# Attention in a four-layer kernel: the second head's shares turned in 32x32 blocks by VectorE and carried by DMAs, and one of four shares evened by ScalarE

## The chip, the cores and the metric

The kernel runs on one core of a Trainium2 chip. The metric is the device time of one execution in microseconds, as the median of several runs. One profiled execution gives the trace from which all rows below are taken. The core has TensorE (PE, with its weight loads as PEld), VectorE (DVE), ScalarE (ACT), GpSimd (POOL) and SyncE (SP), which issues most of the transfers.

## The reference

Four layers run one after the other over x of 16 sequences x 512 tokens x 128: a state-space layer, a layer of 8 experts, attention, and a layer of 48 experts that choose their tokens. Only attention is touched by the change:

```python
def _L1_attn_ref(x, gamma, w_qkv, w_out):          # DIM 128, HEADS 16, DIM_HEAD 64
    xn = rms_norm(x, gamma)
    qkv = xn @ w_qkv
    qkv = qkv.reshape(b, n, 3, HEADS, DIM_HEAD)
    qkv = jnp.transpose(qkv, (2, 0, 3, 1, 4))
    q, k, v = (qkv[0], qkv[1], qkv[2])
    q = q * scale
    sim = jnp.einsum('bhid,bhjd->bhij', q, k)
    attn = jax.nn.softmax(sim, axis=-1)
    out = jnp.einsum('bhij,bhjd->bhid', attn, v)
    out = jnp.transpose(out, (0, 2, 1, 3)).reshape(b, n, DIM_INNER)
    return out @ w_out
```

All of it is float32. The softmax runs over rows of 512 keys; its results are called shares below.

## The kernel before

The program is a fixed list of instructions for each engine, with semaphores between them; nothing is scheduled by a planner. `attention` writes the attention stage. It goes over the 16 sequences (`i`), and in each over 32 **units** (`g`). A unit is one tile of 128 query rows (`t = g % 4`) of one pair of heads (`j = g // 4`, `NPAIR = 8`). So four units in a row share their q, k and v, and are called a block here. Units go two by two: an even and the odd one behind it.

What a unit goes through, with buffers and lines of the profile:

- `score` (TensorE, L1357): the rows of q times k, for both heads, into `s_ps` (two units deep).
- `maxes` (VectorE, L1195): the negated maximum of each row, for both heads in one reduction of 1024.
- `exps` (ScalarE, L1079): the exponentials of one head with their sum, so two per unit, into `probs` (four units deep).
- `invert` (VectorE, L1200): the reciprocal of the two sums, into `inv`.
- `even` (GpSimd, L1043): each head's 128x512 shares times its reciprocal, in place, two per unit.
- `turn` (TensorE, L1369): eight transposes of 128x128 (two heads, four key tiles) against the identity, into `pt_ps`.
- `turn_half` (ScalarE L1086 for the first head, VectorE L1205 for the second): the copies out of `pt_ps` into `probs_t`.
- `weigh` (TensorE, L1381): v (stationary) times the turned shares, eight products, summed over the key tiles in `o_ps`. After a block, ScalarE copies `o_ps` out (`o_copy`, L1092).

TensorE's order is written out by hand in its `sequence`. At an even g: the scores of g + 2 and g + 3, the turn of g, other work (`misc`), the weighing of g - 2 and g - 1. At an odd g: the turn of g, and `misc`. `misc` makes the projections of the next blocks in one shared bank, `m_ps`: k at g % 4 == 0 (L1337), v at g % 4 == 1 (L1343), q at g % 4 == 3 (L1332); VectorE copies each out (L1186, L1191, L1182). At fixed steps of a sequence it also holds the work of the sequence before and of the next: the output projection at `AT_PROJECT` (L1390, 64 records), the turning of the normed rows at `AT_ROW_FLIP` (L1397, copied by ScalarE, L1096), the logits at `AT_LOGITS` (L1403), and the turning of the next sequence's normed x at `AT_FLIP = 26` (L1326, copied by ScalarE, L1075).

VectorE's order at an even g: the maxima of g + 2 and g + 3, its copy of the turned g, then k's copy where it is due; at an odd g: the reciprocals of g + 1 and g + 2, its copy of the turned g, then v's or q's copy. The residual (L1209), the rows' statistics (L1141, L1148) and norm (L1221), the keys (L1241 to L1255) and the next sequence's norm (up to L1175) are put behind these at steps `AT_PROJECT`, `AT_ROW_STATS`, `AT_ROW_NORM`, `AT_KEYS` and `AT_NORM`. GpSimd evens unit g + 2 at step g, and takes two small powers (`root`, `length`). SP's queue has in this stage only the stores of x and of the normed rows, two transfers in a sequence, each behind its wait.

In the fourth layer, which the change does not touch, GpSimd's L1652 and VectorE's L1847 are two instructions that lie beside each other in time. In the first layer SP spreads rows over the partitions (L283).

## Time and profile before

| | us |
|---|---|
| median of 3 runs (lowest, highest) | 3731.76 (3730.63, 3734.12) |
| the profiled execution | 3731.61 |
| its span, first to last instruction | 3728.9 |
| TensorE busy in the span | 3272.0 (88%) |
| VectorE busy | 2697.9 (72%) |
| ScalarE busy | 2176.1 (58%) |
| GpSimd busy | 2761.1 (74%) |

The profile cuts the span into 40 slices of 93 us. Attention fills slices 13 to 34, from about 1205 to 3217 us. Busy shares are means over stages with different limits, so the stage is read by itself. A matmul's end is modelled and matmuls are pipelined; what a step takes is read from one step's start to the next step's start. Idle time of an engine counts only where it is the one that the others wait for.

### The profile page before, as it was taken

The numbers are of one execution on the slowest core, as the hardware profiler recorded it, in microseconds if no ns is written. First come the engines' busy times: TensorE is split into PE (matmuls) and PEld (weight loads), VectorE is DVE, ScalarE is ACT, GpSimd is POOL, SyncE is SP. The second block draws the span as 40 slices with busy tenths as digits, with TensorE's granted clock in tenths as the row PEclk, the third lists the DMA queues.
The fourth block names the chain that finished last, engine by engine and source line by source line (L and its number), as shares of the span: only waits on it lengthen the run. The fifth ranks groups of instructions, "written<-read, shape, count | busy, mean of one in ns | idle before, by whom it ended". The sixth has DMA issues, their size and how long they took to land. (4 is left out here: it accounts for less than half of the span.)

```text
span 3728.9 us, 68217 instructions
## 1 busy us (share of the span) xinstructions
PE 3272.0 (88%) x25409; PEld 2291.9 (61%) x25409; DVE 2697.9 (72%) x4195; ACT 2176.1 (58%) x4229; POOL 2761.1 (74%) x1790
## 2 busy tenths in 40 slices
PE   3788888888887999999999999999999999647775
PEld 1344444434434778778877877888778778534553
DVE  4999999999993766776677667666766676696541
ACT  5788888888872555555555555555555555104443
POOL 3777787777772978887888788878887887306776
PEclk8999999999998999999999999999999999888887
DMA  4001001001000000000000000000000000103444
GB/s 128 29 29 34 33 24 38 30 24 39 29 23 18 1 7 7 2 7 7 7 2 7 7 7 1 7 7 7 2 7 7 5 3 7 38 1 70 86 91 71
DMA packets 75448, 88.71 MB, mean 24 GB/s; under 512 B 17568, under 2 KB 56224, under 8 KB 75040
## 3 DMA queue, kind: packets, MB, share of 16 engines
q1 hardware_dynamic: 56736, 69.93, 6.1%
q0 software_dynamic: 18432, 14.95, 2.9%
q8 instruction: 187, 3.06, 0.3%
q14 instruction: 93, 0.76, 0.1%
HBM read 68.34 MB, written 16.52 MB: 23 GB/s over the span
## 5 line engine op out<-in xcount | busy, mean ns | idle before, releaser
L1043 POOL TENSOR_SCALAR b_probs<-b_probs,b_inv 128x512 f32<-128x512 f32 x1024 | 1585.8, 1566 | 364.7 <-DVE b_inv L1200 363.0
L1079 ACT ACTIVATE b_probs<-b_s_ps,b_neg_max 128x512 f32<-128x512 f32 x1024 | 695.4, 694 | 649.4 <-DVE b_neg_max L1195 649.4
L341 POOL TENSOR_TENSOR choice_place<-a_h,a_c_row 128x1024 f32<-128x1024 f32 x256 | 545.8, 2134 | 233.9 <-DVE a_h L688 228.8
L1195 DVE TENSOR_REDUCE b_neg_max<-b_s_ps 128x2 f32<-128x1024 f32 x512 | 602.2, 1217 | 68.0 <-PE b_s_ps L1357 67.9
L783 PE MATMUL a_y_ps<-choice_place,a_ident_f 128*128 128x512 f32 x1024 | 512.8, 624 | 106.6 <-POOL choice_place L341 94.4
L688 DVE TENSOR_TENSOR_SCAN a_h<-key_home,a_drive 128x1024 f32<-128x1024 f32 x256 | 584.6, 2283 | 25.3
L1369 PE MATMUL b_pt_ps<-attention_ident,b_probs 128*128 128x128 f32 x4096 | 558.6, 279 | 13.1 <-POOL b_probs L1043 12.7
L1369 PEld LDWEIGHTS b_pt_ps<-attention_ident,b_probs 128*128 128x128 f32 x4096 | 438.5, 141 | 146.8 <-issue 102.9
L1357 PE MATMUL b_s_ps<-b_k_t,b_q_t 64*128 64x256 f32 x4096 | 513.7, 390 | 1.9 <-ACT b_probs L1079 1.9
L1381 PEld LDWEIGHTS b_o_ps<-b_probs_t,b_v 128*64 128x64 f32 x8192 | 441.9, 137 | 114.9 <-ACT b_probs_t L1086 72.8
L1381 PE MATMUL b_o_ps<-b_probs_t,b_v 128*64 128x128 f32 x8192 | 503.8, 276 | 0.0
L1205 DVE COPY b_probs_t<-b_pt_ps 128x512 f32<-128x512 f32 x512 | 351.3, 686 | 166.7 <-PE b_pt_ps L1369 162.6
L1086 ACT ACTIVATE b_probs_t<-b_pt_ps 128x512 f32<-128x512 f32 x512 | 304.5, 595 | 281.4 <-PE b_pt_ps L1369 277.8
L1357 PEld LDWEIGHTS b_s_ps<-b_k_t,b_q_t 64*128 64x128 f32 x4096 | 375.9, 187 | 149.5 <-issue 86.4
L783 PEld LDWEIGHTS a_y_ps<-choice_place,a_ident_f 128*128 128x128 f32 x1024 | 184.5, 194 | 299.6 <-POOL choice_place L341 146.2
L681 DVE TENSOR_TENSOR a_drive<-a_du,a_b_ps 128x1024 f32<-128x1024 f32 x256 | 314.2, 1227 | 45.7 <-PE a_b_ps L776 18.3
L1200 DVE RECIPROCAL b_inv<-b_sums 128x2 f32<-128x2 f32 x512 | 86.4, 171 | 236.6 <-ACT b_probs L1079 236.4
L1629 POOL DMA_INDIRECT c_xg<-token_rows,c_slot_token x96 | 107.1, 1115 | 161.3 <-DVE c_slot_token L1929 132.4
L482 ACT ACTIVATE key_home<-a_delta,a_a_neg 128x512 f32<-128x512 bf16 x256 | 183.3, 716 | 69.0 <-DVE a_h L688 61.1
L1079 ACT ACTIVATION_READ_ACCUMULATOR b_probs<-b_s_ps,b_neg_max 128x1 f32 x1024 | 215.4, 210 | 0.0
L1647 POOL DMA_INDIRECT out<-c_yw,c_slot_token x96 | 164.8, 1717 | 53.3 <-issue 26.1
L483 ACT ACTIVATE key_home<-a_delta,a_a_neg 128x511 f32<-128x511 bf16 x256 | 181.0, 707 | 0.0
(226 smaller groups left out, 4525.9 us busy)
## 6 DMA issues: line engine op xcount, KB each, us to landing
a_c_row<-a_c_rows SPq DMA_DIRECT2D x64, 512.0 KB, 3.7
c_w<-in_e_w SPq DMA_DIRECT2D x48, 256.0 KB
out<-x_all SPq DMA_DIRECT2D x16, 256.0 KB, 2.3
token_rows<-b_xl SPq DMA_DIRECT2D x16, 256.0 KB, 2.3
c_w<-in_e_w SPq DMA_DIRECT2D x48, 64.0 KB
token_rows<-x_all SPq DMA_DIRECT2D x1, 1536.0 KB, 11.5
c_xg<-token_rows,c_slot_token POOLq DMA_INDIRECT x96, 2.7
out<-c_yw,c_slot_token POOLq DMA_INDIRECT x96
```

What stands on the lines that cost most here:

```text
L341: pool.tensor_tensor(hc[:, n % 2, :, :], h[:, n % 4, :, :], c_row[:, n, :].unsqueeze(1).to_broadcast([P, 2, SEQ]), ALU.mult).then_inc(hc_m ...
L681: dve.tensor_tensor(drive[:, :, :], du[:, par, :, :], b_ps[:, :].unsqueeze(1).to_broadcast([P, 2, SEQ]), ALU.mult).then_inc(drove, 1)
L688: dve.tensor_tensor_scan(h[:, n % 4, :, :].rearrange("p a b -> p (a b)"), decay[:, n % 4, :, :].rearrange("p a b -> p (a b)"), drive[:, :, ...
L783: ins = pe.matmul(y_ps[:, k, :], ident_f[:, :], hc[:, n % 2, k, :], start=n == 0, stop=n == NST - 1)
L1043: pool.tensor_scalar(probs[:, g % 4, h, :], probs[:, g % 4, h, :], inv[:, g % 4, h:h + 1], None, ALU.mult).then_inc(evened, 1)
L1079: ins = act.activation(probs[:, g % 4, h, :], s_ps[:, g % 2, h, :], ACT.Exp, bias=neg_max[:, g % 2, h:h + 1], accum_out=sums[:, g % 2, h:h ...
L1086: act.activation(probs_t[:, g % 4, 0, :, :], pt_ps[:, 0, :, :], ACT.Copy).then_inc(turn_out_act, 1)
L1195: dve.tensor_reduce(neg_max[:, g % 2, :], s_ps[:, g % 2, :, :], AX.X, ALU.max, negate=True).then_inc(maxed, 1)
L1205: dve.tensor_copy(probs_t[:, g % 4, 1, :, :], pt_ps[:, 1, :, :]).then_inc(turn_out_dve, 1)
L1357: ins = pe.matmul(s_ps[:, g % 2, h, cols], q_t[own_rows, j % 2, t * P:(t + 1) * P], k_t[own_rows, j % 2, cols], start=half == 0, stop=half ...
L1369: ins = pe.transpose(pt_ps[:, h, kt, :], probs[:, g % 4, h, kt * P:(kt + 1) * P], ident[:, :])
L1381: ins = pe.matmul(o_ps[h * DH:(h + 1) * DH, t * P:(t + 1) * P], v[:, j % 2, kt, h * DH:(h + 1) * DH], probs_t[:, g % 4, h, kt, :], start=k ...
```

## The change

The second head's shares no longer go through TensorE. VectorE turns each 32x32 square of them where it stands (`block_turn`, from `probs` into `blocks`). A 128x512 tile of shares is 4 x 16 such squares; a square that is turned in itself still has to go to the partitions that belong to its keys. After the four units of a block, SP issues 16 transfers of 64 KB (`move`), for each group `a` of 32 source partitions and each group `k` of 32 target partitions one, from `blocks` into `moved_t`; both are two blocks deep. `weigh` reads the second head from `moved_t`, in four pieces of 32 columns.

So that the transfers have time, weighing goes from two units behind the turning to eight (`LAG`); `probs_t` holds ten units of the first head alone (`T_RING`), and v four blocks (`V_RING`). The output projection, rows and logits move from steps 2, 6, 10 to 10, 14, 18, and VectorE's steps with them; the stores of x and rows go behind the third block's transfers in SP's queue.

Each unit now has four transposes, those of the first head, into one half of `pt_ps`, by turns; ScalarE copies them out. GpSimd evens the second head of a unit first, and the first head only of even units. ScalarE evens the first head of odd units (`even` in its block), ahead of the exponentials of the next pair.

```diff
+        BLOCK = 32
+        LAG = 8
+        T_RING = LAG + 2
+        V_RING = 4
+        GROUPS = P // BLOCK
+        MOVES = 16 * GROUPS * GROUPS
...
-        AT_PROJECT, AT_ROW_FLIP, AT_LOGITS, AT_FLIP = 2, 6, 10, 26
-        AT_ROW_STATS, AT_ROW_NORM = 3, 5
-        AT_KEYS = {11: 0, 12: 1, 13: 2}
+        AT_PROJECT, AT_ROW_FLIP, AT_LOGITS, AT_FLIP = 10, 14, 18, 26
+        AT_ROW_STATS, AT_ROW_NORM = 11, 13
+        AT_KEYS = {19: 0, 20: 1, 21: 2}
...
+            def move(n):
+                sp.wait_ge(blocked, TPB * (n + 1))
+                if n >= 2:
+                    sp.wait_ge(summed, TPB * (n - 1))
+                for a in range(GROUPS):
+                    for k in range(GROUPS):
+                        sp.dma_start(moved_t[k * BLOCK:(k + 1) * BLOCK, n % 2, a, :, :, :],
+                                     blocks[a * BLOCK:(a + 1) * BLOCK, n % 2, k, :, :, :]).then_inc(moved[n % 2], 16)
...
+            for i in range(NB):
+                for j in range(NPAIR):
+                    move(i * NPAIR + j)
+                    if j == AT_PROJECT // TPB and i:
+                        store(i - 1)
+            store(NB - 1)
...
-                for h in range(2):
-                    pool.tensor_scalar(probs[:, g % 4, h, :], probs[:, g % 4, h, :], inv[:, g % 4, h:h + 1], None,
-                                       ALU.mult).then_inc(evened, 1)
+                pool.tensor_scalar(probs[:, g % 4, 1, :], probs[:, g % 4, 1, :], inv[:, g % 4, 1:2], None,
+                                   ALU.mult).then_inc(evened_second, 1)
+                if g % 2 == 0:
+                    pool.tensor_scalar(probs[:, g % 4, 0, :], probs[:, g % 4, 0, :], inv[:, g % 4, 0:1], None,
+                                       ALU.mult).then_inc(evened_first, 1)
...
+                act.wait_ge(blocked, i * NU + g - 3) if h == 1 and i * NU + g >= 4 else None
...
+            def even(i, g):
+                act.wait_ge(inverted, i * NU + g + 1)
+                act.activation(probs[:, g % 4, 0, :], probs[:, g % 4, 0, :], ACT.Copy,
+                               scale=inv[:, g % 4, 0:1]).then_inc(evened_act, 1)
...
                 for g in range(NU):
+                    if g % 2 == 0:
+                        even(i, g + 1)
...
-            def turn_half(i, g, first):
-                dve.wait_ge(turned, i * NU + g + 1)
-                dve.wait_ge(summed, i * NU + g - 3) if not first or g >= 4 else None
-                dve.tensor_copy(probs_t[:, g % 4, 1, :, :], pt_ps[:, 1, :, :]).then_inc(turn_out_dve, 1)
+            def block_turn(i, g):
+                n = i * NPAIR + g // 4
+                dve.wait_ge(evened_second, i * NU + g + 1)
+                dve.wait_ge(moved[n % 2], MOVES * (n // 2)) if g % 4 == 0 and n >= 2 else None
+                dve.transpose(blocks[:, n % 2, :, g % 4, :, :].rearrange("p k t q -> p t k q"),
+                              probs[:, g % 4, 1, :].rearrange("p (t k c) -> p t k c", t=TPB,
+                                                              c=BLOCK)).then_inc(blocked, 1)
...
-                pe.wait_ge(evened, 2 * (i * NU + g) + 2)
...
-                for h in range(2):
-                    for kt in range(TPB):
-                        ins = pe.transpose(pt_ps[:, h, kt, :], probs[:, g % 4, h, kt * P:(kt + 1) * P], ident[:, :])
+                pe.wait_ge(evened_act if g % 2 else evened_first, (i * NU + g) // 2 + 1)
+                pe.wait_ge(turned_out, i * NU + g - 1) if not first or g >= 2 else None
+                for kt in range(TPB):
+                    ins = pe.transpose(pt_ps[:, g % 2, kt, :], probs[:, g % 4, 0, kt * P:(kt + 1) * P], ident[:, :])
                 ins.then_inc(turned, 1)
...
+                pe.wait_ge(turned_out, i * NU + g + 1)
                 if t == 0:
-                    pe.wait_ge(v_out, i * NPAIR + j + 1)
-                    pe.wait_ge(o_out, i * NPAIR + j) if not first or j else None
+                    pe.wait_ge(moved[n % 2], MOVES * (n // 2 + 1))
+                    pe.wait_ge(v_out, n + 1)
+                    pe.wait_ge(o_out, n) if n else None
                 for kt in range(TPB):
                     for h in range(2):
+                        shares = moved_t[:, n % 2, :, t, kt, :] if h else probs_t[:, (i * NU + g) % T_RING, kt, :]
...
-                    for behind in (g - 2, g - 1) if g % 2 == 0 else ():
+                    for behind in (g - LAG, g - LAG + 1) if g % 2 == 0 else ():
```

Where it moves instructions, at three places of the program. TensorE at a step with g % 4 == 0, from the turn (`b_pt_ps`) over k's projection to the weighing (`b_o_ps`), before:

```order
L1369 MATMUL b_pt_ps<-attention_ident,b_probs 128x128 [waits b_turn_out_dve,b_turn_out_act,b_evened]
L1369 MATMUL b_pt_ps<-attention_ident,b_probs 128x128 x7
L1337 MATMUL b_m_ps<-b_xn_t,attention_w_k 128x512 [waits b_q_out]
L1381 MATMUL b_o_ps<-b_probs_t,b_v 64x128 [waits b_turn_out_dve,b_turn_out_act]
L1381 MATMUL b_o_ps<-b_probs_t,b_v 64x128 x7
```

and with the change:

```order
L1415 MATMUL b_pt_ps<-attention_ident,b_probs 128x128 [waits b_turned_out,b_evened_first]
L1415 MATMUL b_pt_ps<-attention_ident,b_probs 128x128 x3
L1386 MATMUL b_m_ps<-b_xn_t,attention_w_k 128x512 [waits b_q_out]
L1429 MATMUL b_o_ps<-b_probs_t,b_v 64x128 [waits b_v_out,b_o_out,b_moved_even,b_turned_out]
L1429 MATMUL b_o_ps<-b_moved_t,b_v 64x128
```

The turn has four transposes for eight and waits for one evened share, the weighing opens a block and waits for its transfers, and its products come by turns from `probs_t` and `moved_t`. VectorE over an odd step and the next even one, before:

```order
L1200 RECIPROCAL b_inv<-b_sums 128x2 [waits b_exped] x2
L1205 COPY b_probs_t<-b_pt_ps 128x512 [waits b_summed,b_turned]
L1182 TENSOR_SCALAR b_q_t<-b_m_ps 128x512 [waits b_scored,b_q_made]
L1195 TENSOR_REDUCE b_neg_max<-b_s_ps 128x2 [waits b_scored] x2
L1205 COPY b_probs_t<-b_pt_ps 128x512 [waits b_summed,b_turned]
L1186 COPY b_k_t<-b_m_ps 128x512 [waits b_k_made]
```

and with the change:

```order
L1245 RECIPROCAL b_inv<-b_sums 128x2 [waits b_exped] x2
L1252 STREAM_TRANSPOSE b_blocks<-b_probs 128x4x4x32 [waits b_evened_second]
L1227 TENSOR_SCALAR b_q_t<-b_m_ps 128x512 [waits b_scored,b_q_made]
L1240 TENSOR_REDUCE b_neg_max<-b_s_ps 128x2 [waits b_scored] x2
L1252 STREAM_TRANSPOSE b_blocks<-b_probs 128x4x4x32 [waits b_moved_even,b_evened_second]
L1231 COPY b_k_t<-b_m_ps 128x512 [waits b_k_made]
```

The block turn stands in the copy's place and waits for GpSimd in TensorE's place. ScalarE over an even and an odd step, before:

```order
L1079 ACTIVATE b_probs,b_sums<-b_s_ps,b_neg_max 128x512 [waits b_maxed]
L1086 ACTIVATE b_probs_t<-b_pt_ps 128x512 [waits b_summed,b_turned]
L1079 ACTIVATE b_probs,b_sums<-b_s_ps,b_neg_max 128x512
L1079 ACTIVATE b_probs,b_sums<-b_s_ps,b_neg_max 128x512 [waits b_maxed]
L1079 ACTIVATE b_probs,b_sums<-b_s_ps,b_neg_max 128x512
L1086 ACTIVATE b_probs_t<-b_pt_ps 128x512 [waits b_summed,b_turned]
```

and with the change:

```order
L1120 ACTIVATE b_probs<-b_probs,b_inv 128x512 [waits b_inverted]
L1113 ACTIVATE b_probs,b_sums<-b_s_ps,b_neg_max 128x512 [waits b_maxed]
L1126 ACTIVATE b_probs_t<-b_pt_ps 128x512 [waits b_summed,b_turned]
L1113 ACTIVATE b_probs,b_sums<-b_s_ps,b_neg_max 128x512 [waits b_blocked]
L1113 ACTIVATE b_probs,b_sums<-b_s_ps,b_neg_max 128x512 [waits b_maxed]
L1113 ACTIVATE b_probs,b_sums<-b_s_ps,b_neg_max 128x512 [waits b_blocked]
L1126 ACTIVATE b_probs_t<-b_pt_ps 128x512 [waits b_summed,b_turned]
```

The evening of the odd unit is put ahead of the pair's first exponentials, and the second head's exponentials have a wait on the block turn of four units earlier.

## Rows read from the trace of the kernel before

**Rows 1.** Stretches: busy us and instructions of each engine, granted clock, DMA share, GB/s

```profile
core 0: us, PE busy (x) PEld busy (x) DVE busy (x) ACT busy (x) POOL busy (x), PEclk, DMA share, GB/s
400.00:500.00 100.00, 81.54 (x308) 39.73 (x307) 91.27 (x94) 82.26 (x108) 77.62 (x46) 0.98 0.08 27
...
1500.00:2000.00 500.00, 497.49 (x4814) 397.89 (x4815) 347.37 (x642) 268.53 (x684) 410.07 (x276) 1.00 0.02 6
```

**Rows 2.** Costliest groups, the page: busy, mean ns of one, idle before

```profile
L1043 POOL TENSOR_SCALAR b_probs<-b_probs,b_inv 128x512 f32<-128x512 f32 x1024 | 1585.8, 1566 | 364.7 <-DVE b_inv L1200 363.0
L1369 PE MATMUL b_pt_ps<-attention_ident,b_probs 128*128 128x128 f32 x4096 | 558.6, 279 | 13.1 <-POOL b_probs L1043 12.7
```

**Rows 3.** In order of time, two pairs of units: start us, us, engine, instructions

```profile
2311.56 2.00 PE L1357 MATMUL b_s_ps<-b_k_t,b_q_t 64*128 64x256 f32 x16
...
2312.74 2.36 DVE L1195 TENSOR_REDUCE b_neg_max<-b_s_ps 128x2 f32<-128x1024 f32 x2 [0.38 <-PE b_s_ps L1357]
...
2313.49 1.09 PE L1369 MATMUL b_pt_ps<-attention_ident,b_probs 128*128 128x128 f32 x8
...
2314.42 1.02 PE L1337 MATMUL b_m_ps<-b_xn_t,attention_w_k 128*128 128x512 f32 x2
...
2315.01 0.68 DVE L1205 COPY b_probs_t<-b_pt_ps 128x512 f32<-128x512 f32 x1
...
2315.37 1.97 PE L1381 MATMUL b_o_ps<-b_probs_t,b_v 128*64 128x128 f32 x32
2315.61 0.68 DVE L1186 COPY b_k_t<-b_m_ps 128x512 f32<-128x512 f32 x1
...
2316.21 0.16 DVE L1200 RECIPROCAL b_inv<-b_sums 128x2 f32<-128x2 f32 x1
...
2316.57 6.19 POOL L1043 TENSOR_SCALAR b_probs<-b_probs,b_inv 128x512 f32<-128x512 f32 x4 [1.44 <-DVE b_inv L1200]
...
2317.27 1.09 PE L1369 MATMUL b_pt_ps<-attention_ident,b_probs 128*128 128x128 f32 x8
...
2319.18 1.60 PEld L1357 LDWEIGHTS b_s_ps<-b_k_t,b_q_t 64*128 64x128 f32 x16
...
2323.60 0.17 DVE L1200 RECIPROCAL b_inv<-b_sums 128x2 f32<-128x2 f32 x1 [0.28 <-ACT b_probs L1079]
...
2323.97 6.19 POOL L1043 TENSOR_SCALAR b_probs<-b_probs,b_inv 128x512 f32<-128x512 f32 x4 [1.21 <-DVE b_inv L1200]
...
2325.92 1.60 PEld L1357 LDWEIGHTS b_s_ps<-b_k_t,b_q_t 64*128 64x128 f32 x16 [0.76 <-issue]
```

**Rows 4.** In order of time, the end of the stage

```profile
3182.54 12.36 POOL L1043 TENSOR_SCALAR b_probs<-b_probs,b_inv 128x512 f32<-128x512 f32 x8 [1.21 <-DVE b_inv L1200]
...
3191.87 1.09 PE L1369 MATMUL b_pt_ps<-attention_ident,b_probs 128*128 128x128 f32 x8 [1.99 <-POOL b_probs L1043]
...
3198.70 7.41 PE L1390 MATMUL b_m_ps<-attention_w_o,b_o_t 128*128 128x128 f32 x64 [0.69 <-ACT b_o_t L1092]
```

**Rows 5.** In order of time, the next sequence's flip and first projection

```profile
2309.74 0.71 ACT L1075 ACTIVATE b_xn_t<-b_m_ps,b_gain 128x512 f32<-128x512 f32 x1
...
2310.51 1.13 PE L1332 MATMUL b_m_ps<-b_xn_t,attention_w_q 128*128 128x512 f32 x2
```

**Rows 6.** SP's issues in order of time, and transfers with median us to landing

```profile
39.84 1.76 SPq L283 DMA_DIRECT2D a_c_row<-a_c_rows  x4
...
out<-x_all SPq DMA_DIRECT2D x16, 256.0 KB, 2.3
...
choice_place<-in_place SPq DMA_DIRECT2D x1, 1024.0 KB, 5.0
```

**Rows 7.** Groups of 1500 to 3100 us, and the line of xn, 2000 to 3000

```profile
L1141 DVE BATCH_NORM_STATS2 b_stats<-x_all 128x6 f32<-128x128 f32 x104 | 22.3, 276 | 0.0
L1221 DVE TENSOR_SCALAR b_xl<-x_all,b_moments,b_rstd 128x128 f32<-128x128 f32 x48 | 19.4, 546 | 0.0
...
L1175 DVE TENSOR_SCALAR b_xn<-x_all,b_moments,b_xscale x32: 337/343/346, 2044.1 to 2919.0; 128x128 f32<-128x128 f32 x32
```

**Rows 8.** The line of the rows (ns min/median/max), and two instructions side by side

```profile
L1221 DVE TENSOR_SCALAR b_xl<-x_all,b_moments,b_rstd x32: 334/578/703, 2106.0 to 2981.4; 128x128 f32<-128x128 f32 x32
...
3227.17 6.67 POOL L1652 TENSOR_TENSOR x_all<-x_all,c_top_row 128x3072 f32<-128x3072 f32 x1 [17.39 <-DVE c_top_row L1963]
3227.29 6.59 DVE L1847 TENSOR_SCALAR c_bit<-c_count 128x24 f32<-128x24 f32 x1
```

More of the change, by code:

```diff
@@ L929, in attention @@
         k_t = sb("k_t", [P, 2, SEQ])
-        v = sb("v", [P, 2, TPB, P])
+        v = sb("v", [P, V_RING, TPB, P])
         neg_max = sb("neg_max", [P, 2, 2])
@@ L934, in attention @@
         inv = sb("inv", [P, 4, 2])
-        probs_t = sb("probs_t", [P, 4, 2, TPB, P])
+        probs_t = sb("probs_t", [P, T_RING, TPB, P])
+        blocks = sb("blocks", [P, 2, TPB, TPB, TPB, BLOCK])
+        moved_t = sb("moved_t", [P, 2, TPB, TPB, TPB, BLOCK])
         o_t = sb("o_t", [P, HEADS // 2, SEQ])
@@ L971, in attention @@
         inverted = sem("inverted")
-        evened = sem("evened")
+        evened_second = sem("evened_second")
+        evened_first = sem("evened_first")
+        evened_act = sem("evened_act")
         turned = sem("turned")
-        turn_out_act = sem("turn_out_act")
-        turn_out_dve = sem("turn_out_dve")
+        turned_out = sem("turned_out")
+        blocked = sem("blocked")
+        moved = [sem("moved_even"), sem("moved_odd")]
         summed = sem("summed")
@@ L1009, in _, with store @@
                 sp.dma_start(dst, src).then_inc(c["last"][1], 16)
-            for i in range(NB):
+            def move(n):
[6 more added lines that the diff above has]
+                                     blocks[a * BLOCK:(a + 1) * BLOCK, n % 2, k, :, :, :]).then_inc(moved[n % 2], 16)
+            def store(i):
                 sp.wait_ge(x3_done, i + 1)
@@ L1081, in exps @@
                 ins.then_inc(exped, 1) if h == 1 else None
+            def even(i, g):
+                act.wait_ge(inverted, i * NU + g + 1)
+                act.activation(probs[:, g % 4, 0, :], probs[:, g % 4, 0, :], ACT.Copy,
+                               scale=inv[:, g % 4, 0:1]).then_inc(evened_act, 1)
             def turn_half(i, g, first):
                 act.wait_ge(turned, i * NU + g + 1)
-                act.wait_ge(summed, i * NU + g - 3) if not first or g >= 4 else None
-                act.activation(probs_t[:, g % 4, 0, :, :], pt_ps[:, 0, :, :], ACT.Copy).then_inc(turn_out_act, 1)
+                act.wait_ge(summed, i * NU + g - T_RING + 1) if not first or g >= T_RING else None
+                act.activation(probs_t[:, (i * NU + g) % T_RING, :, :], pt_ps[:, g % 2, :, :],
+                               ACT.Copy).then_inc(turned_out, 1)
             def o_copy(i, j):
@@ L1109, in sequence @@
                         turn_half(i, g, first)
-                    if g % 4 == 1:
-                        if g > 1:
-                            o_copy(i, g // 4 - 1)
+                    if g % 4 == 3:
+                        j = (g - LAG) // 4
+                        if j >= 0:
+                            o_copy(i, j)
                         elif not first:
-                            o_copy(i - 1, NPAIR - 1)
+                            o_copy(i - 1, NPAIR + j)
                     if g == AT_FLIP and more:
@@ L1125, in _ @@
             sequence(NB - 1, False, False)
-            o_copy(NB - 1, NPAIR - 1)
+            for j in range(NPAIR - LAG // 4, NPAIR):
+                o_copy(NB - 1, j)
             row_flip(NB - 1)
@@ L1189, in v_copy @@
                 dve.wait_ge(v_made, n * NPAIR + j + 1)
-                dve.wait_ge(summed, n * NU + 4 * j - 4) if not first or j >= 2 else None
-                dve.tensor_copy(v[:, j % 2, :, :].rearrange("p k d -> p (k d)"), m_ps[:, :]).then_inc(v_out, 1)
+                dve.wait_ge(summed, n * NU + 4 * (j - V_RING + 1)) if not first or j >= V_RING else None
+                dve.tensor_copy(v[:, j % V_RING, :, :].rearrange("p k d -> p (k d)"), m_ps[:, :]).then_inc(v_out, 1)
             def maxes(n, g):
@@ L1265, in sequence @@
                         invert(i, g + 2)
-                    turn_half(i, g, first)
+                    block_turn(i, g)
                     if g % 4 == 3:
@@ L1456, in sequence @@
                     misc(i, g, first, more)
-                    for behind in (g - 2, g - 1) if g % 2 == 0 else ():
+                    for behind in (g - LAG, g - LAG + 1) if g % 2 == 0 else ():
                         if behind >= 0:
-                            weigh(i, behind, first)
+                            weigh(i, behind)
                         elif not first:
-                            weigh(i - 1, NU + behind, False)
+                            weigh(i - 1, NU + behind)
             norm_turn(0, first=True)
@@ L1473, in _ @@
             sequence(NB - 1, False, False)
-            weigh(NB - 1, NU - 2, False)
-            weigh(NB - 1, NU - 1, False)
+            for behind in range(NU - LAG, NU):
+                weigh(NB - 1, behind)
             out_project(NB - 1)
```

16 lines of the change are left out of this document (6 added, 10 removed).

## The prediction

> **What bounds the kernel now.** I read the stretches first, then the groups of instructions in the attention stage, then the order in time of two pairs of units. Attention runs from about 1205 to 3217 us of the span. Between 1500 and 2000 us TensorE is busy 497.49 of 500 us at a granted clock of 1.00 (2.4 GHz), VectorE 347, ScalarE 269, GpSimd 410, and the 16 DMA engines move 6 GB/s [rows 1]. A busy TensorE need not be a full one, so the starts have to be read too. A "unit" is one 128-row tile of one pair of heads; there are 16 x 32 = 512. Units go two by two. In a pair of units that starts at g % 4 == 0 (pair A) TensorE starts the scores at 2311.56, the turn of the first unit at 2313.49, the K projection at 2314.42, the weighing at 2315.37, and the next pair's scores at 2319.18 (their first weight load); the other kind (pair B) takes from there to 2325.92 [rows 3]. So A is 7.62 us, B 6.74 us, and each step starts as the one before has gone through. TensorE bounds the stage by what it has to do, and the other engines have slack in the mean.
>
> **Part 1: half of the turning leaves TensorE.** Before, a unit has 8 transposes of 128x128 (4096 records for 512 units [rows 2]). Eight take 0.93 us from start to start (2313.49 to 2314.42) [rows 3], 0.116 us each. Four go: 0.465 us x 512 = **238 us** off TensorE's queue. Matmul counts of scores, projections and weighing stay. The weighing now reads half of its moving operand in four pieces of 32 columns; no row shows such a read. I take it at nothing; from above, a moved half that streamed at half the rate would add half of a unit's weighing (two units take 2315.37 to 2317.27, 1.90 us, so 0.95 for one [rows 3]), 0.48 us, which would take back all of the 0.465. I take nothing because every operand here has elements that lie side by side in each piece, and keep the bound among what would prove me wrong.
> New lengths if nothing waits: A 7.62 - 0.93 = 6.69 us, B 6.74 - 0.93 = 5.81 us.
>
> **Part 2: what is late next.** The chain from scores to turn did not get shorter. Count it from the start S of a pair's scores: the first maximum starts at S + 1.18 (2312.74), the reciprocal of the first unit at S + 4.65 in A (2316.21) and S + 4.42 in B (2323.60), where A has the K copy on VectorE ahead of it. GpSimd starts 0.36 us later (2316.57, 2323.97) [rows 3]. It takes 1.57 us a share by the page's mean [rows 2], in a row 3.09 us for two (12.36 us for eight), and TensorE's turn starts 0.06 us after (eight done by 3194.90; the turn of the third unit at 3191.87 follows six done, 3191.81) [rows 4]. The first unit's first head is now GpSimd's second share, so the turn of the next pair's first unit can't start before S + 4.65 + 0.36 + 3.09 + 0.06 = S + 8.16 (A) or S + 7.93 (B). TensorE arrives there 1.93 us into the next pair: S + 8.62 after A, S + 7.74 after B. So **A has 0.46 us of slack, and B lacks 0.19 us**. Before, the same sum had 1.4 and 0.7 us of slack. The third share of a pair (of four before) ends at S + 9.7, and GpSimd starts again at S + 10.4 at the earliest: it has no lack of time. The odd unit's first head is ScalarE's, 0.6 us of work as its other 128x512 passes, in the hole of more than 2 us in which it waits for the maxima, and is needed 2.5 us after the pair's first turn: it costs nothing. If that hole were gone it would cost its 0.6 us per pair.
>
> What VectorE does between the maxima and the reciprocals is now on this chain. Its block turn replaces a copy of 128x512 that holds it 0.60 us (2315.01 to 2315.61) [rows 3]. The trace of before has no VectorE transpose. Nearest from below is that copy, 0.60; from above a pass over twice the elements, the maximum of 1024, half of 2.36 us [rows 3], 1.2 us. I take 0.60, since the block turn handles 512 elements per partition. Then an undisturbed pair keeps the numbers above. But once per sequence VectorE also does statistics, rows and keys. Four BN_STATS are 0.9 us, twice; the rows 1.6 us; xn 1.4 us [rows 7]; aggregates, roots and keys of 0.4 to 1.3 us come in six more places. Before, the slack swallowed them. I walked the 16 pairs of a sequence with two rules: the next turn waits for (lateness of the maxima + extra work ahead of the reciprocal - slack - own wait), and lateness passes on as (lateness + extra work at the end of the pair - 0.75) after A and (+ 0.13) after B, never under zero. TensorE waits before the pairs that start at g = 4, 8 and 0 for 0.19 each; g = 14 for 0.4 (statistics behind the residual), 16 for 1.45 (rows, statistics, ScalarE's row copy), 20 for 0.3, 22 for 0.7, 24 for 0.85. The Q projection of the next sequence also waits for ScalarE's flip: the flip ends at 2310.44 and the projection starts at 2310.51 [rows 5], TensorE now comes there 0.93 us sooner, so it waits 0.95. Together 5.2 us in a sequence, of which the first and the last have a part: 15 x 5.2 = **78 us**. Bounds: zero waits, 0; block turns at 1.2 us, where every pair is 0.6 later, lateness no longer drains and the walk gives about 13 us a sequence, 200 us.
>
> **Part 3: the DMAs.** Each block of four units adds 16 transfers of 64 KB on SP's queue, 128 x 16 = 2048 in all, and 1 MB per 12.5 us or more. SP issues one in 0.44 us (four in 1.76), and 1 MB lands in 5.0 us as one transfer, 256 KB in 2.3 us [rows 6]. So a block is issued in 16 x 0.44 = 7.0 us and has landed some 2.3 us later: 9.3. It starts when the fourth block turn is done, about 6.5 us after the scores of its pair B, and the weighing that needs it comes three pairs on, at 5.81 + 6.69 + 5.81 + 1.93 + 0.47 + 0.95 = 21.7 us. It has 15.2 us and needs 9.3: hidden, unless one transfer costs over (15.2 - 2.3) / 16 = 0.8 us. The wait on the sums of two blocks earlier is over just before the fourth turn. Behind these waits on SP stand only the stores of x and of the rows, whose users (the rows' next tile a sequence later, the logits' copy eight units later) come more than 20 us later.
> The Trainium skill ("DMA: Bandwidth & Descriptors", section "Rules for kernel authors") speaks against this part: it advises one large transfer and says that small ones, under 64 KB, mostly pay overhead. These are right at that size; by the rule they would be mostly overhead, which is a matter of time here only past the 0.8 us just worked out, so it changes the sum by nothing.
>
> **Part 4: the end.** LAG goes from 2 units to 8. In the first four pairs weighing is missing, worth some 3 us after the chain's waits. At the end TensorE waits for the last block: its 9.3 us and four weighings (3.8 us) stand where two weighings (1.9 us) stood, with an end of GpSimd's work that is one share (1.5 us) sooner. That is 9.3 + 3.8 - 1.9 - 1.5 = 9.7, less 3: some 7. TensorE is idle for some 6 us there; if its clock falls to 1.2 GHz the last weighings and the output projection (7.41 us at full clock [rows 4]) take up to 10 us more. I take not quite half: **11 us**, bounds 7 and 17.
>
> **Sum.** The profiled execution took 3731.6 us (span 3728.9, the rest lies around it), the median is 3731.8. 3731.6 - 238 + 78 + 11 = **3583 us**, 4% less.
>
> **The rivals.**
> (a) The block turn is slow (1.2 us). For it: a transpose of 4-byte elements is unseen here. Against: 512 elements. 3731.6 - 238 + 200 + 11 = 3705. Chance 0.14.
> (b) VectorE and GpSimd exclude each other. Rows bear it out for some forms: VectorE's rows take 334 to 703 ns an instruction while GpSimd is at work, and one small VectorE instruction took 6.59 us beside one of GpSimd of 6.67 us [rows 8]. If the block turn is such a form, it waits for the end of a share, 0.8 us in the mean, twice in a pair, and GpSimd then waits 0.6. VectorE's chain is later by at least 0.8 us in every pair: 256 pairs x (0.8 less the mean slack 0.15) = 170 us on top: 3583 + 170 = 3753, slower. It decides from 149 / 256 + 0.15 = 0.73 us of lateness in a pair. Against: the maxima and the PSUM copies run beside GpSimd's shares at an even length. The Trainium skill ("SBUF — State Buffer", section "Who interferes with whom") names copy, cast and tensor_scalar as the forms that take the shared ports, and says that an instruction with one SBUF input outside those modes doesn't contend; by it this rival is out, and the long rows above, which are tensor_scalar, agree. Chance 0.07.
> (c) The transfers bind: at c us each a block takes 16c, against 15.6 us that two pairs and their share of the sequence's work take now (a sequence is 124.9 us and holds 8 blocks: xn takes four instructions in each, and the first and the last of 32 stand at 2044.1 and 2919.0 [rows 7], 874.9 less 0.9 over 7 sequences). From c = 0.98 us on the kernel is slower than before; at 1.1 us it is 128 x (17.6 - 15.6) = 256 us slower, 3990. Against it the 0.44 us. Chance 0.05.
> (d) The waits of part 2 don't come, because the pieces overlap better than my rules: 3731.6 - 238 + 10 + 7 = 3511. Chance 0.12.
> (e) TensorE's clock. It is granted 0.98 at 82 of 100 us busy [rows 1]; here it stays near 95 of 100, so within 20 us, inside the forecast's own range.
>
> **How the numbers follow.** The forecast (3545 to 3640 by itself: waits of 3 to 8 us a sequence) gets 0.62. The range runs from (d) to (a), 3505 to 3710, and leaves out (b), (c) and the edges. What a measurement can tell from no change is about 0.2%, 7.5 us. Faster: forecast, (a), (d): 0.86 after taking 0.02 for a worse (a). Same: 0.03. Slower: (b) and (c) for the most part, 0.11.
>
> **What would show it.** Right: four transposes a unit in TensorE's rows; a sequence at about 115 us against 124.9; TensorE's idle time put down to GpSimd's share, before even units, more after units 13 and 19 to 23; the block turn at 0.6 to 0.7 us at an even length; the weighing never waiting for a DMA but at the end. Wrong: block turns of two lengths or over 1 us; weighings longer than 0.95 us a unit; weighings that wait for the moved blocks; transfers issued more than 0.8 us apart; a granted clock under 0.97 in the stage.

## Result, and the profile after

| | us | ratio to before (95% interval) |
|---|---|---|
| kernel before, median of 4 runs (lowest, highest) | 3731.72 (3730.63, 3734.12) | |
| changed kernel, median of 4 runs | 3570.62 (3567.54, 3572.45) | 0.9567 (0.955 to 0.9583) |
| its profiled execution | 3567.54 | |
| span of that execution | 3565.7 | |

The changed kernel is 161 us faster. The forecast was 3583, so it stands 12 us too high. Against the profiled execution, on which the sum was built, it is 15.5 us too high. That is close enough to look like a sum in which each term was right. It wasn't: three terms were mis-sized, and their errors work against each other.

The stretches of the stage in the changed kernel, with the columns of [rows 1]:

```profile
core 0: us, PE busy (x) PEld busy (x) DVE busy (x) ACT busy (x) POOL busy (x), PEclk, DMA share, GB/s
1500.00:2000.00 500.00, 485.22 (x4715) 373.68 (x4712) 370.29 (x706) 335.92 (x823) 342.89 (x234) 1.00 0.32 80
2000.00:2500.00 500.00, 487.28 (x4731) 377.12 (x4727) 364.31 (x693) 331.44 (x812) 340.07 (x232) 1.00 0.32 80
```

Against [rows 1], TensorE now has 13 to 15 us of idle time in 500 where it had 2.5; GpSimd fell from 410 to 341, ScalarE rose from 269 to 333, the DMA engines from 6 to 80 GB/s. The granted clock stayed at 1.00. TensorE does less and also waits, and the list of its waits from 1500 to 2900 us (who waited for what: us in total, times, longest) says for whom:

```profile
PEld b_pt_ps L1415 <- POOL b_probs L1076: 68.0, 99, 1.3
...
PE b_pt_ps L1415 <- POOL b_probs L1076: 26.5, 51, 0.9
...
PEld b_m_ps L1381 <- ACT b_xn_t L1108: 14.1, 13, 1.1
...
PE b_m_ps L1381 <- ACT b_xn_t L1108: 11.0, 13, 0.8
```

L1415 is the turn on TensorE, L1076 GpSimd's evening of the first head, L1381 the Q projection, L1108 the flip. These are the two waits that part 2 names, and matmuls wait for nothing else in that stretch (the other rows are of weight loads, which run ahead of their matmuls). The group (busy us, mean ns | idle before) that answers to the second of [rows 2]:

```profile
L1415 PE MATMUL b_pt_ps<-attention_ident,b_probs 128*128 128x128 f32 x2048 | 335.1, 286 | 42.3 <-POOL b_probs L1076 38.7
```

And, line by line, the block turn, the weighing of either head and the transfers (ns min/median/max, first and last start us):

```profile
L1252 DVE STREAM_TRANSPOSE b_blocks<-b_probs x512: 671/692/711, 1213.7 to 3012.3; 128x512 f32<-128x512 f32 x171
...
L1429 PE MATMUL b_o_ps<-b_probs_t,b_v x4096: 272/273/445, 1237.1 to 3032.6; 128*64 128x128 f32 x196
...
L1429 PE MATMUL b_o_ps<-b_moved_t,b_v x4096: 272/273/472, 1237.2 to 3032.6; 128*64 128x128 f32 x196
...
L1031 SPq DMA_DIRECT2D b_moved_t<-b_blocks x2048: 507/591/1900, 1222.6 to 3024.5; - x187
```

The turn is 2048 matmuls in place of 4096. The block turn has one length, 671 to 711 ns. The weighing that reads the moved half in four pieces takes the same 273 ns as the one that reads side by side. A transfer holds SP's queue for 591 ns in the median, not for 440. The same view names who waited for the transfers, with us and times, over the whole execution:

```profile
  PE b_o_ps L1429: 6.0, 1
```

So the weighing waited for a transfer once, and that was at the end of the stage. For each of the 127 blocks before, the last transfer had landed 0.6 us or more ahead of its weighing, 4.6 us in the median.

Some pairs of the changed kernel in order of time (start us, us):

```profile
2053.54 2.00 PE L1406 MATMUL b_s_ps<-b_k_t,b_q_t 64*128 64x256 f32 x16
...
2056.41 0.66 PE L1415 MATMUL b_pt_ps<-attention_ident,b_probs 128*128 128x128 f32 x4 [0.87 <-POOL b_probs L1076]
...
2074.67 2.00 PE L1406 MATMUL b_s_ps<-b_k_t,b_q_t 64*128 64x256 f32 x16
...
2077.13 0.65 PE L1415 MATMUL b_pt_ps<-attention_ident,b_probs 128*128 128x128 f32 x4 [0.46 <-POOL b_probs L1076]
...
2079.61 0.66 PE L1415 MATMUL b_pt_ps<-attention_ident,b_probs 128*128 128x128 f32 x4
...
2080.10 1.02 PE L1381 MATMUL b_m_ps<-b_xn_t,attention_w_q 128*128 128x512 f32 x2
...
2081.06 2.00 PE L1406 MATMUL b_s_ps<-b_k_t,b_q_t 64*128 64x256 f32 x16
...
2083.57 0.66 PE L1415 MATMUL b_pt_ps<-attention_ident,b_probs 128*128 128x128 f32 x4 [0.52 <-POOL b_probs L1076]
```

A turn stands 1.93 us after its scores when nothing waits, as in [rows 3]. Here it is 2.87 at g = 16, 2.46 at 22 and 2.51 at 24. The scores of the pairs of one sequence start at 2027.20 and, of the next, at 2140.82: 113.62 us, where the walk gave about 115 and the kernel before took 124.9.

### The profile page after: what moved, and what is told of

It reads as the page before. It is cut to its first block and busy times, and to the rows that moved or that the text cites. A ratio compares the mean times of both kernels' runs of the same rounds, so it can differ in the third digit from the quotient of the medians.

```text
span 3565.7 us, 65520 instructions
## 1 busy us (share of the span) xinstructions
PE 3057.8 (86%) x23361; PEld 2072.5 (58%) x23361; DVE 2648.7 (74%) x4195; ACT 2320.6 (65%) x4485; POOL 2364.4 (66%) x1534
## 5 line engine op out<-in xcount | busy, mean ns | idle before, releaser
L1073 POOL TENSOR_SCALAR b_probs<-b_probs,b_inv 128x512 f32<-128x512 f32 x512 | 801.9, 1566 | 578.7 <-DVE b_inv L1245 578.7
L1429 PE MATMUL b_o_ps<-b_moved_t,b_v 128*64 128x128 f32 x4096 | 505.8, 277 | 0.0
L1429 PEld LDWEIGHTS b_o_ps<-b_moved_t,b_v 128*64 128x64 f32 x4096 | 444.3, 138 | 0.0
L1076 POOL TENSOR_SCALAR b_probs<-b_probs,b_inv 128x512 f32<-128x512 f32 x256 | 400.4, 1564 | 0.0
L1415 PE MATMUL b_pt_ps<-attention_ident,b_probs 128*128 128x128 f32 x2048 | 335.1, 286 | 42.3 <-POOL b_probs L1076 38.7
L1252 DVE STREAM_TRANSPOSE b_blocks<-b_probs 128x512 f32<-128x512 f32 x512 | 356.0, 696 | 2.3 <-POOL b_probs L1073 2.3
L1415 PEld LDWEIGHTS b_pt_ps<-attention_ident,b_probs 128*128 128x128 f32 x2048 | 214.6, 141 | 179.6 <-POOL b_probs L1076 93.8
```

Of the source, the lines that this page charges most:

```text
L1073: pool.tensor_scalar(probs[:, g % 4, 1, :], probs[:, g % 4, 1, :], inv[:, g % 4, 1:2], None, ALU.mult).then_inc(evened_second, 1)
L1076: pool.tensor_scalar(probs[:, g % 4, 0, :], probs[:, g % 4, 0, :], inv[:, g % 4, 0:1], None, ALU.mult).then_inc(evened_first, 1)
L1252: dve.transpose(blocks[:, n % 2, :, g % 4, :, :].rearrange("p k t q -> p t k q"), probs[:, g % 4, 1, :].rearrange("p (t k c) -> p t k c", ...
L1415: ins = pe.transpose(pt_ps[:, g % 2, kt, :], probs[:, g % 4, 0, kt * P:(kt + 1) * P], ident[:, :])
L1429: ins = pe.matmul(o_ps[h * DH:(h + 1) * DH, t * P:(t + 1) * P], v[:, j % V_RING, kt, h * DH:(h + 1) * DH], shares, start=kt == 0, stop=kt ...
```

## Experiments

Each is one edit to the changed kernel unless it says otherwise. The kernel before took 3729.69 us beside e1 to e4, 3730.64 beside e5 to e8 and 3730.54 beside e9, so the series can be set side by side to some 2 us.

**e1, the order of GpSimd's two shares.** My theory for the turn's wait: on even units GpSimd does the second head's share first, so the one that TensorE wants stands behind 1.5 us that nobody is waiting for.

```diff
-                pool.tensor_scalar(probs[:, g % 4, 1, :], ...).then_inc(evened_second, 1)
                 if g % 2 == 0:
                     pool.tensor_scalar(probs[:, g % 4, 0, :], ...).then_inc(evened_first, 1)
+                pool.tensor_scalar(probs[:, g % 4, 1, :], ...).then_inc(evened_second, 1)
```

> The change, with GpSimd's two shares of an even unit in the other order: the first head, which TensorE's turn waits for, before the second. Theory (the chain from scores over GpSimd to the turn sets TensorE's waits): the turn's share is ready 1.55 us sooner, TensorE's waits before turns, 2.8 us in a sequence of the changed kernel (0.94, 0.58, 0.53, 0.28 and three of 0.15), go to zero, the wait of 1.1 us for ScalarE's flip stays; 16 x 2.8 = 44 us less, 3527 us, a sequence at 110.8 us. Rival (VectorE's amount of work or the banks of scores hold the pairs back, GpSimd is only the last to report): the waits move to another releaser, the time stays within 10 us of 3571.

Measured 3523.29 us, 0.9444 (0.9429 to 0.946): 47 us better than the changed kernel. Its waits from 1500 to 2900 us:

```profile
PEld b_m_ps L1381 <- ACT b_xn_t L1108: 14.1, 13, 1.1
...
PEld b_pt_ps L1415 <- POOL b_probs L1074: 0.3, 1, 0.3
```

The turn's waits are gone (99 of them became one) and the flip's are untouched. The term "waits" of the prediction is confirmed in its cause, and its part for the turn is 47 us by the medians (by the traces a sequence takes 111.02 us in place of 113.63, which is 42 us in 16).

**e7, the flip.** ScalarE copies the next sequence's flip after three exponentials and a copy; here it goes ahead of the three exponentials.

```diff
                         if g == AT_ROW_FLIP and not first:
                             row_flip(i - 1)
+                        if g == AT_FLIP and more:
+                            norm_flip(i + 1)
                         exps(i, g + 2, 1)
...
-                    if g == AT_FLIP and more:
-                        norm_flip(i + 1)
```

> The change with ScalarE's copy of the next sequence's flipped x put ahead of the pair's last three exponentials, where the row copy stands too, instead of behind them. Theory (the Q projection waits 1.1 us for that copy in 15 sequences): that wait goes, the exponentials are 0.6 us later in a pair whose next turn had 0.4 us of slack and more work ahead: 10 to 16 us less, 3558 us. Rival (the delayed chain gives it back as a wait before the next turn): 3571.

Measured 3555.93, 0.9523 (0.9502 to 0.9544): 15 us better (by the traces 112.82 us a sequence, 13 us in 16). The row of L1381 is gone, and the turn's waits rose a little, from 68.0 to 76.6 us of weight loads, since the exponentials behind the flip come later.

**e8, both.**

> Both edits: the first head's share first on GpSimd, and ScalarE's flip copy early. Theory: the gains add up, 44 + 16 us: 3511 us, a sequence at 109.7 us, which is what TensorE's steps take without any wait. Rival (one wait hides behind the other): no better than the first edit alone, 3527.

Measured 3505.39, 0.9393 (0.9373 to 0.9414). From 2000 to 2500 us:

```profile
2000.00:2500.00 500.00, 500.00 (x4874) 388.96 (x4874) 378.47 (x742) 340.75 (x838) 352.61 (x242) 1.00 0.33 83
```

TensorE doesn't wait at all, and a sequence takes 109.9 us (2012.78 to 2122.69). All that the change could give in the stage is there, and both edits together give 65 us, near the sum of 47 and 15. By the traces they give 60 (3.7 us a sequence), some 5 more than 42 and 13, since the waits that e7 alone had added to the turn are gone too. This version beats both kernels.

**e2, are the transfers hidden?** All transfers are left out, and the second head's products are made from the unmoved squares, so the weighing waits for the block turns alone; the buffer is four deep rather than two. The output isn't the reference's.

> The transfers are left out: the weighing reads the second head's squares where VectorE wrote them, four blocks deep, behind a wait for VectorE alone, so the products of the second head are of other numbers than the reference's. Theory (transfers are hidden but at the end): the stage's sequences stay at 113.6 us, only the end loses its wait of some 12 to 14 us: 3557 us. Rival (2048 transfers of 64 KB cost the engines something in the stage too): well under 3545.

Measured 3561.41, 0.9549 (0.9533 to 0.9565): 9 us better. From 2000 to 2500 us:

```profile
2000.00:2500.00 500.00, 487.11 (x4725) 377.05 (x4724) 364.21 (x688) 332.67 (x816) 340.61 (x232) 1.00 0.02 6
```

TensorE is busy 487.11 of 500, with the transfers 487.28; the turn's waits are 68.2 us against 68.0, and a sequence takes 113.65 us against 113.63. So 74 GB/s in the background cost nothing here. The gain lies at the end of the stage: 7.5 us of it can be seen in the traces (part 4 below), where the theory had 12 to 14; the rest of the 9 is within the 2 us by which the series can differ.

**e4, where the transfers bind (rival c).** Half of the transfers are cut in two: 24 for a block, the same bytes.

```diff
+                        parts = 2 if a < 2 else 1
+                        for part in range(parts):
+                            ts = slice(part * TPB // parts, (part + 1) * TPB // parts)
-                        sp.dma_start(moved_t[..., n % 2, a, :, :, :], blocks[..., n % 2, k, :, :, :])
+                            sp.dma_start(moved_t[..., n % 2, a, ts, :, :], blocks[..., n % 2, k, ts, :, :])
```

> Half of the 16 transfers of a block are cut in two, so 24 of 64 and 32 KB for the same bytes. In the changed kernel SP issues one in 0.65 us (31 in 20.66 us) and a block has 15.2 us from its last turn to its weighing. Theory (the issue is what a transfer costs, whatever its size): 24 x 0.65 = 15.6 us of issue in a block that lasts 14.2, so SP binds and TensorE's weighing waits for transfers: 128 x 1.4 = 180 us, 3750 us. Rival (the issue goes with the bytes): 10.4 us as before, 3571 us.

Measured 3856.5, 1.0343 (1.0324 to 1.0361): slower than the kernel before, by more than expected. SP's queue in order of time:

```profile
1999.73 40.77 SPq L1034 DMA_DIRECT2D b_moved_t<-b_blocks  x59
```

The stretch from 2000 to 2500 us:

```profile
2000.00:2500.00 500.00, 437.27 (x4118) 339.23 (x4118) 321.13 (x621) 291.37 (x714) 299.37 (x205) 0.98 0.27 70
```

Two of the waits from 1500 to 2900 us:

```profile
DVE b_blocks L1255 <- DMA b_moved_t<-b_blocks: 139.9, 60, 4.4
...
PE b_o_ps L1432 <- issue: 132.9, 55, 4.3
```

And one place in order of time, from TensorE's rows and from VectorE's:

```profile
2021.39 0.29 PE L1432 MATMUL b_o_ps<-b_probs_t,b_v 128*64 128x128 f32 x1 [2.93 <-issue]
...
2021.39 0.71 DVE L1255 STREAM_TRANSPOSE b_blocks<-b_probs 128x512 f32<-128x512 f32 x1 [2.99 <-DMA b_moved_t<-b_blocks]
```

59 issues in 40.77 us are 0.69 us each, one behind the other with no pause (from start to start 0.63 in the median, and one in twenty over 1 us): a block costs 24 x 0.69 = 16.6 us on the queue, more than the 14.2 us that it had (113.6 / 8). The kernel is slower than the changed one by 286 us, 2.2 for each of 128 blocks, and 14.2 + 2.2 = 16.4 is that queue's pace. Halving a transfer didn't shorten its issue. The weighing that opens a block and the block turn that wants the same block's buffer start together, 0.09 us after the block's last transfer has landed, here and in 93 of 127 blocks: both engines wait for the transfers themselves. (The profile calls TensorE's wait "issue", as it finds no releaser; the time of landing shows what it is.) The busy share of the 16 DMA engines (0.27) was lower than in the changed kernel, so it is the issuing and not the carrying that binds. The 0.44 us of [rows 6] were of another transfer, and the threshold of 0.8 us worked out in part 3 was nearer than it looked: 0.59 to 0.69 were taken of it. The rule weighed there (the Trainium skill, "DMA: Bandwidth & Descriptors", section "Rules for kernel authors": coalesce small transfers, under 64 KB it is mostly overhead) is borne out by this run, 286 us for the same bytes in 1.5 times as many pieces.

**e3, the block turn twice.** VectorE turns each share a second time, 0.7 us more on its queue in each unit (the two starts stand 0.72 to 0.74 us apart), to size rival (a).

> Each block turn is made twice in a row by VectorE, the second behind the first, so the block turn costs 1.2 to 1.3 us where it costs 0.6 to 0.7. It is the price of the rival of a slow block turn. Theory (the walk of the prediction: lateness of VectorE passes into the chain and does not drain): waits of 13 us in a sequence against 5.2 in the walk, so about 8 more, 16 x 8 = 125 us: 3695 us. Rival (VectorE has 22% of its time idle, so 0.65 us more in a unit is mostly absorbed): under 3620.

Measured 3654.68, 0.9796 (0.978 to 0.9813): 84 us over the changed kernel where my walk gave 125; the rival, that most is absorbed, wanted less than 3620, and isn't borne out either. VectorE is busy 440.12 of 500 us, TensorE 466.37, and the waits are nearly all the turn's:

```profile
PEld b_pt_ps L1420 <- POOL b_probs L1077: 136.8, 155, 1.9
```

The walk overstates by a third or more, here (9.1 us of waits in a sequence measured, 13 walked) as in the forecast itself (3.9 measured, 5.2 walked). Rival (a) would have given about 3655 at most, not 3705. What the walk gets wrong I can't say from these runs. Its rule that lateness fades by 0.75 us in a pair A is the suspect, and that is only argued.

**e5 and e6, ScalarE's share.** e5 is the kernel before with ScalarE's evening of the odd units' first head and nothing else of the change. e6 is the changed kernel with GpSimd evening all shares.

> The kernel before, with ScalarE evening the first head of odd units in GpSimd's place; nothing else. Theory (TensorE alone bounds the kernel before, GpSimd has slack): a share off GpSimd gives nothing but some 1.5 us at the end of the stage, 3730 us, within 0.2%. Rival (GpSimd at 82% busy holds TensorE now and then): 10 us and more less.

> The change with the evening of all four shares of a pair on GpSimd, second head first in each unit. Theory (the chain): four shares take 6.2 us of pairs that last 5.9 and 6.8; GpSimd's end of one pair meets the next pair's first reciprocal, and the odd unit's share is ready 11.05 us after the scores where TensorE wants it at 11.2: at most 0 to 2 us of waits more in a sequence, more where VectorE is late: 3571 to 3600 us, I take 3585. Rival (GpSimd's amount of work binds as soon as TensorE is faster): over 3620.

e5 took 3729.3, 0.9994 (0.9984 to 1.0004): no difference. e6 took 3592.38, 0.9619 (0.9596 to 0.9641): 22 us worse than the changed kernel. A wait of e6 from 1500 to 2900 us:

```profile
PEld b_pt_ps L1412 <- POOL b_probs L1075: 99.3, 184, 1.1
```

Its stretch from 2000 to 2500 us:

```profile
2000.00:2500.00 500.00, 483.19 (x4677) 370.81 (x4676) 370.58 (x689) 291.26 (x748) 446.89 (x301) 1.00 0.32 79
```

The same edit is worth nothing in the kernel before (in the trace of e5 a sequence is 0.26 us shorter, 4 us in all, which the medians don't show) and 22 us in the changed one. There GpSimd is busy 447 of 500 us, so it isn't full; 3592 is near the 3585 of the chain and far from the rival's 3620 and more, in which GpSimd's amount of work binds. That ScalarE does its share for nothing ("it costs nothing") is what e5 shows.

**e9, the last block from two queues.** e8 with the last block's transfers issued half from SP and half from ScalarE, which is idle there; e8 was run again beside it.

```diff
+            act.wait_ge(blocked, TPB * (last + 1))
+            act.wait_ge(summed, TPB * (last - 1))
+            for a in range(GROUPS // 2, GROUPS):
+                for k in range(GROUPS):
+                    act.dma_start(moved_t[...], blocks[...]).then_inc(moved[last % 2], 16)
```

> The kernel of e8_both, with the last block's 16 transfers issued half from SyncE's queue and half from ScalarE's, which has nothing to do there (in e8_both its idle time ahead of L1133 at 2972.35 is 9.57 us). In the changed kernel the last 16 issues follow each other 0.65 us apart, 10.3 us, and land 2.0 us later, while TensorE waits. If this issue time is what the end waits for, 8 issues each in two queues take 5.2 us, and the kernel is 5 us faster than e8_both run beside it: 3500 us against 3505. Rival: the issues of both queues share one resource (the descriptors are made or the data are carried no faster), then the pitch doubles to 1.3 us in each queue and nothing is gained: 3505. Half speed of TensorE's clock after the wait may end sooner too, as the idle stretch is shorter: up to 3 us more.

> The kernel of e8_both once more, beside e9_last_block_two_queues, as 5 us between them are less than what two separate series can tell. Every theory: 3505 us, within 5 us, 0.939 of the kernel before.

Measured 3502.61 (3500.61 to 3505.6) against 3505.39 (3504.89 to 3506.06). Their profiled spans are 3498.8 and 3504.2. ScalarE's queue in e9:

```profile
2953.95 5.14 ACTq L1175 DMA_DIRECT2D b_moved_t<-b_blocks  x8
```

The line of the residual in e9 (first and last start in us):

```profile
L1265 DVE TENSOR_TENSOR x_all<-x_all,b_m_ps x16: 687/689/689, 1350.7 to 2975.5; 128x512 f32<-128x512 f32 x16
```

And in e8 beside it:

```profile
L1258 DVE TENSOR_TENSOR x_all<-x_all,b_m_ps x16: 687/689/689, 1350.5 to 2980.8; 128x512 f32<-128x512 f32 x16
```

Eight issues took 5.14 us, 0.64 each, beside SP's eight at the same pace: the two queues didn't slow each other, the rival's doubled pitch is out, and the residual comes 5.3 us sooner. The medians show 2.8 us; single runs of e9 reach 3505 as well, so the gain is some 2 to 5 us, 0.1%, at the edge of what was measured. The Trainium skill ("DMA: Bandwidth & Descriptors", section "Rules for kernel authors") says that spreading DMAs over issuing engines doesn't add bandwidth and only saves issue time. The issue time was what this end waited for, and on its saving the trace agrees. The other half isn't tested: from 2950 to 2960 us the rate rose from 98 to 145 GB/s, but the 16 DMA engines were busy for 0.40 and 0.59 of that time, so their bandwidth wasn't the limit.

## Why the prediction was right, step by step

**TensorE is the bound, and the stage is read from starts.** Right: waits taken off TensorE's path in e1, e7 and e8 came out of the time, and work taken off other engines or queues in the stage (e2, e5) did not, within what the medians can tell.

**Part 1, 238 us. Over by 15.** The four-piece read costs nothing, as taken. But undisturbed pairs are now 6.75 (2067.92 to 2074.67, and 2095.80 to 2102.55) and 5.86 us (2102.55 to 2108.41), not 6.69 and 5.81. Four transposes take 0.49 us from start to start (2079.61 to 2080.10 above) where I had taken half of the eight's 0.93, 0.465: a group of four is dearer than half of a group of eight. The saving is 0.87 a pair, 256 x 0.87 = 223 us.

**Part 2, 78 us of waits. Cause right, size over by 35.** Per sequence the turn waits 0.14, 0.15 and 0.15 before g = 0, 4 and 8 (0.19 each predicted), 0.28 at 14 (0.4), 0.94 at 16 (1.45), none at 20 (0.3), 0.53 at 22 (0.7), 0.58 at 24 (0.85); the projection waits 1.1 for the flip (0.95). Together 3.9 rather than 5.2. The sum also forgot that the kernel before had some 1.0 us of such waits in a sequence, which these replace: its turns at 2237.37 and 2267.32 stood 2.29 and 2.20 after their scores (0.6); the pair at 2275.22 takes 6.96 us where an undisturbed one takes 6.73; and the pair with the flip is 1.11 us shorter in e8 than before (6.29 and 7.40), where the turn alone gives 0.87, so the projection had waited 0.24 for the flip. What is left can be read from the length of a sequence. It fell from 124.87 to 113.63 us, by 11.2, where the turn alone gives 13.9: 2.7 us, 16 x 2.7 = 43 us. The two culprits were right, and so were the places but for g = 20; e1 and e7 took them away one by one: 47 and 15 us.

**Block turn at 0.60 us. Right.** At the end two in a row take 1.29 us, so 0.60 is the pitch and 0.69 the length:

```profile
3008.69 1.29 DVE L1252 STREAM_TRANSPOSE b_blocks<-b_probs 128x512 f32<-128x512 f32 x2
```

The copy in [rows 3] was the right neighbour: same elements, same time. The Trainium skill ("Vector Engine (DVE) Microarchitecture Reference", section "The reshape front-end and per-opcode configuration") says of the transpose mode that it sustains one element per cycle and lane. The trace agrees as far as it goes: 512 elements in 0.60 us are 1.17 ns each, as in the copy; the length of a cycle is measured nowhere here. Rival (b), the exclusive lock, is out: no block turn of 512 exceeds 711 ns beside GpSimd's 1565 ns shares.

**Part 3, transfers hidden. Right, on a term that was wrong.** The issue was 0.44 us in the sum and is 0.59 (its length) to 0.65 (from start to start, with some longer ones among them), so a block needs 16 x 0.65 + 2.0 = 12.4 of the 15.2 us, not 9.3. The median to landing (2.0) was close to the 2.3 taken. e2 shows it hidden; the 4.6 us between landing and weighing, and e4, show how little was left.

**Part 4, the end, 11 us. Under by 5.** From the last pair's scores to the last residual the kernel before took 22.5 us (3183.64 to 3206.15) and the changed one 38.7 (3002.34 to 3041.05). That is 16.2 more, and 1.7 us of saved turning that part 1 has counted already lie in the same stretch. The start of the stage gave back 1.9, not 3: its first sequence is 13.15 us shorter, a later one 11.24. So the end cost 16.2 + 1.7 - 1.9 = 16 us. SP's last issues in order of time:

```profile
3004.44 20.66 SPq L1031 DMA_DIRECT2D b_moved_t<-b_blocks  x31
```

The weighing that waits for them:

```profile
3026.62 0.45 PE L1429 MATMUL b_o_ps<-b_probs_t,b_v 128*64 128x128 f32 x1 [6.04 <-DMA b_moved_t<-b_blocks]
```

The stretches there, columns as above:

```profile
3010.00:3020.00 10.00, 7.94 (x98) 7.25 (x100) 0.71 (x1) 1.69 (x3) 2.28 (x2) 0.83 0.38 93
3020.00:3030.00 10.00, 3.96 (x43) 3.75 (x41) 0.00 (x0) 0.60 (x1) 0.00 (x0) 0.76 0.27 66
3030.00:3040.00 10.00, 9.31 (x93) 9.07 (x90) 0.00 (x0) 0.60 (x1) 0.00 (x0) 0.90 0.01 2
```

The idle time (6.04 us) and the fall of the clock (0.76) are there as told. e2, which has the same end without transfers, prices both. From the last turn's start to the last residual it takes 18.6 us (3020.47 to 3039.06), the changed kernel 26.1 (3014.94 to 3041.05), 7.5 more. The last block's first weighing starts 6.7 us after that turn in e2 (3027.21) and 11.7 in the changed kernel (3026.62): 4.9 us of waiting for the transfers. From that weighing to the output projection's start e2 takes 4.4 us (3031.61) and the changed kernel 7.0 (3033.60), for the same products. These 2.6 us go with the granted clock, 0.76 and 0.90 from 3020 to 3040 us against 0.94 and 1.00 in e2; the prediction had put 4. From the projection to the residual both take 7.4. e2's own end is 8.3 us longer than that of the kernel before (30.8 us from the last scores, 3008.24 to 3039.06, and 22.5): six more weighings are 5.7 at full clock, and how the rest divides isn't settled. The granted clock was 0.89 in e2 from 3010 to 3020 us and 1.00 in the kernel before from 3190 to 3200. e9 took 5 us away by halving the issues.

**The sum again.** 3731.6 - 223 + 43 + 16 = 3568, and the profiled execution took 3567.5. The saving was 15 us too large, the waits 35 too large and the end 5 too small. The first and the last pull the forecast down and the second pulls it up, so part of its nearness is luck: with the waits alone put right it would have been 3548. e8 tests the first term by itself: its sequence is 15.0 us shorter than before, 13.9 from the turn and 1.0 from the old waits. Rival (d), no waits, didn't come: the waits of part 2 were there. e8, in which they are taken away, took 3505 where (d) had 3511. Rival (c) didn't come with 16 transfers a block; its mechanism is what e4 shows with 24.

## What to carry to other kernels

When work is taken from the engine that bounds a loop, count the slack that each chain into it had before: here it was 1.4 and 0.7 us against 0.9 us of shortening, and that told which waits would appear and where; then put first, on each helper engine, the piece that the bound engine asks for first (e1, 47 us for two lines in another order). Count a queue of many small transfers by the time between issues of the same kind of transfer, and leave room: 16 fitted into a block, 24 made the kernel slower than before. Cost half of a back-to-back group by the group's own start-up, not by halving it.

## What was unexpected of the hardware

- The issue of a transfer from SBUF to SBUF of 32 partitions held the queue for 0.59 us in the median, at 64 KB and at 32 KB alike, against 0.44 us for the four loads of [rows 6]. In a row the issues followed each other 0.63 us apart in the median and 0.65 to 0.69 in the mean, as some took up to 1.9 us. On ScalarE's queue it was 0.64 us, with both queues at that pace at once.
- Transfers of 74 GB/s through the same SBUF changed neither TensorE's busy time (487.11 and 487.28 us of 500) nor GpSimd's share (1565 ns; 1566 before).
- A moving operand in four strided pieces of 32 columns streamed at the same 273 ns.
- Evening a 128x512 share took ScalarE 0.73 us in the mean, a little more than the 0.6 us taken from its other passes, and GpSimd 1.56.
